# Moving the last PSUM copy of each group of four tiles ahead of the next group's first evictions, on ScalarE, in the attention mix stage

### What does this kernel compute?

```
attn = softmax(einsum('bhcn,bhdn->bhcd', q, k) * temperature)   # q, k normalised
out  = einsum('bhcd,bhdn->bhcn', attn, v)                       # v as blocks of 4x4 pixels
out  = from_blocks(out)
x    = x + conv1x1(out, proj_w)
```

### What was edited?

ScalarE's `turned_out` of a group's last tile (`i = 3`) used to come after the two `take` copies of the next group's first tile. Now it comes at the end of its own group, before those `take` copies. The separate call behind the loop goes. The other three tiles of a group keep their order, and TensorE's and VectorE's code is unchanged.

```diff
                         if i:
                             if i == 1 and not early:
                                 act.wait_ge(o_done, N * (j - 1))
                             turned_out(n - 1, s, i - 1)
-                        elif not first:
-                            turned_out(n - 1, 1 - s, NB - 1)
+                    turned_out(NB * j + NB - 1, s, NB - 1)
 
                 act.wait_ge(mixed_clear, 1)
                 group(0, 0, first=True, early=True)
@@
                     group(2 * i, 0)
                     group(2 * i + 1, 1)
-                turned_out(NB * GROUPS - 1, 1, NB - 1)
```

### Where does the old version spend its time?

How to read it: one execution, slowest core, us unless ns; L and a number is a source line. 1 busy time by engine, 2 the same in 40 slices (tenths; PEclk the granted TensorE clock), 3 DMA queues, 4 the chain that set the end, 5 groups by cost and what they waited for, 6 DMA issues and landing times. The chain is left out here.

```text
span 10243.5 us, 212145 instructions
## 1 busy us (share of the span) xinstructions
PE 9245.2 (90%) x72264; PEld 8908.1 (87%) x72264; DVE 7669.4 (75%) x15533; ACT 6279.9 (61%) x11047; POOL 2993.3 (29%) x4335
## 2 busy tenths in 40 slices
PE   3999999999999998999899999999999999999000
PEld 3999999999999997777699999999999999999000
DVE  8888888777777775666677777777899987777333
ACT  3777777777777774444466668999633346666000
POOL 0000000000000000000166666666666666666000
PEclk9999999999999998999999999999999999999555
DMA  8888887666666665999889886777666657777999
GB/s 268 169 169 168 168 171 144 131 129 133 136 131 135 135 131 144 292 288 292 232 193 201 198 199 190 220 208 218 206 209 220 205 186 197 201 199 188 376 432 394
DMA packets 770603, 2101.31 MB, mean 205 GB/s; under 512 B 58976, under 2 KB 633728, under 8 KB 674256
## 3 DMA queue, kind: packets, MB, share of 16 engines
q1 hardware_dynamic: 629824, 1744.21, 66.4%
q0 software_dynamic: 34304, 151.01, 5.8%
q10 hardware_dynamic: 106368, 204.76, 5.6%
HBM read 1344.55 MB, written 754.97 MB: 205 GB/s over the span
## 5 line engine op out<-in xcount | busy, mean ns | idle before, releaser
L1520 ACT CAST hi<-rough 112x256 fp32r<-112x256 f32 x4096 | 1666.3, 407 | 1414.1 <-DVE rough L1433 1365.9
L1353 PE MATMUL scan_ps<-hi,scan_high 112*112 112x256 f32 x12264 | 2126.0, 282 | 31.1 <-ACT hi L1520 31.1
L1433 DVE SCALAR_TENSOR_TENSOR rough<-scan_ps,scan_bias,lines 112x256 f32<-112x256 f32 x4086 | 2137.5, 523 | 18.3 <-issue 13.9
L1364 PE MATMUL scan_ps_low<-lo,scan_high 112*112 112x256 f32 x12264 | 2134.1, 283 | 0.9 <-POOL lo L1465 0.7
L1359 PE MATMUL scan_ps_low<-hi,scan_low 112*112 112x256 f32 x12264 | 2123.3, 282 | 0.0
L463 PE MATMUL conv_ps<-tap_low,x_high 128*128 128x432 f32 (+2 forms) x6144 | 1905.5, 310 | 0.0
L463 PE MATMUL conv_ps<-tap_high,x_low 128*128 128x432 f32 (+2 forms) x6144 | 1904.2, 310 | 0.0
L463 PE MATMUL conv_ps<-tap_high,x_high 128*128 128x432 f32 (+2 forms) x6144 | 1882.1, 306 | 10.7 <-DVE x_edge L659 7.3
L1353 PEld LDWEIGHTS scan_ps<-hi,scan_high 112*112 112x112 f32 x12264 | 1693.6, 176 | 32.4 <-ACT hi L1520 31.8
L1364 PEld LDWEIGHTS scan_ps_low<-lo,scan_high 112*112 112x112 f32 x12264 | 1684.9, 176 | 5.6 <-POOL lo L1465 2.3
L1359 PEld LDWEIGHTS scan_ps_low<-hi,scan_low 112*112 112x112 f32 x12264 | 1686.3, 176 | 0.0
(11 more groups left out here) (141 smaller groups left out, 11617.8 us busy)
## 6 DMA issues: line engine op xcount, KB each, us to landing
raw<-x SPq DMA_DIRECT2D x764, 256.0 KB, 4.9
d_rows<-lines SPq DMA_DIRECT2D x32, 3584.0 KB, 30.2
u_cols<-lines SPq DMA_DIRECT2D x64, 1792.0 KB, 13.1
r_cols<-lines SPq DMA_DIRECT2D x32, 3584.0 KB, 24.3
lines<-u_cols SPq DMA_DIRECT2D x31, 3584.0 KB, 16.5
lines<-r_cols SPq DMA_DIRECT2D x30, 3584.0 KB, 16.5
lines<-d_rows SPq DMA_DIRECT2D x30, 3360.0 KB, 15.6
v_blocks<-xs ACTq DMA_DIRECT2D x128, 768.0 KB, 4.5
```

Source lines behind the costliest of these rows:

```text
L1353: last = nc.tensor.matmul(ps[:, b, 0:LP], high[:, shift], hi[:, b, (k - 1) % 2, shift:shift + LP], start=shift == 0, stop=shift == 2)
L1364: last = nc.tensor.matmul(ps_low[:, b, 0:LP], high[:, shift], lo[:, b, shift:shift + LP], start=False, stop=shift == 2)
L1433: nc.vector.scalar_tensor_tensor(rough[:, b, k % 2], ps[:, b, 0:LP], bias, line(way, s, k % T, b, kept), ALU.add, ALU.add).then_inc(rough_ ...
L1520: nc.scalar.copy(hi[:, b, k % 2, 1:LP + 1], rough[:, b, k % 2]).then_inc(hi_ready[b], 1)
```

### What were the times without the change?

| | before |
|---|---|
| median of 3 executions | 10245.08 us (10238.18 to 10251.1) |
| profiled execution | 10245.08 us, span 10243.5 us |
| TensorE (PE) busy over the span | 9245.2 us (90%) |
| VectorE (DVE) busy | 7669.4 us (75%) |
| ScalarE (ACT) busy | 6279.9 us (61%) |
| first and last start of `turned_out` copies | 4012.9 and 5040.3 us |

### What was expected?

TensorE was taken to bound the stage; 63 boundary stalls of 1.1 us make 69 us, less a little for slack gained, about 68 us on 10245: 10313 us, between 10298 and 10329 us.

### Did it help?

The edit cost 0.52% of the run time.

| | before | after |
|---|---|---|
| median | 10245.7 us (10238.18 to 10254.05, 6 runs) | 10299.18 us (10296.98 to 10303.58, 6 runs) |
| ratio | | 1.0052, 95% interval 1.0039 to 1.0064 |
| profiled execution, span | 10243.5 us | 10300.5 us |
| TensorE busy over the span | 9245.2 us | 9250.3 us |
| first and last start of `turned_out` | 4012.9 and 5040.3 us | 4013.3 and 5100.1 us |

The change costs 53.5 us at the medians, 0.5%. From the first to the last `turned_out` it was 1027.4 us and is 1086.8 us: 59.4 us more in this stage, against 57.0 us that the whole span gained. The stage is where the time went; its 512 evictions, 256 copies of `t_ps` and 3072 matmuls of the products are the same in both traces.

What follows compares the result with a forecast made beforehand.

Steps and rivals of the forecast that it cites:

- What bounds the stage: In this stage TensorE sets the pace, busy 240.00 of 240 us; the DMA engines are as full but hardly waited for.
- The mechanism: At each group boundary ScalarE waits for the transposes, copies t_ps (1.01 us), then evicts (0.86 us), so TensorE's next products stall.
- Nothing wins the stall back: After a boundary TensorE is full for the rest of the group, so all 63 stalls of 1.1 us add up to 69 us.
- The slack of the evictions: Before the change, the two evictions of a_ps end at 4506.79 and the next products start at 4507.71: 0.92 us of slack.
- this restart: After the evictions TensorE restarts weight loads and passes semaphores: next products near 4508.8 after evictions end about 4508.71, give or take 0.15 us.
- The size of one stall: At each of 63 group boundaries the next products start near 4508.8 instead of 4507.71: 1.1 us, give or take 0.15.
- What was to come off: VectorE and the transfers gain slack, at most the few us of their waits, leaving about 68 of 69 us.
- The ways to another outcome: Full DMA engines set the pace, time stays near 10245 us (same: chance 0.04); or a lower granted clock makes it larger.

### Why was the prediction right, and which term it had too large?

**What bounds the stage: right.** The prediction said that TensorE sets the pace, with the DMA engines just as full but not waited for. TensorE was busy for 240 us of 240 before. In the changed kernel it stands idle for 11.9 us of 240, and that for ScalarE. With three quarters of the residual's reload left out of the changed kernel, the DMA share fell from 1.00 to 0.72 and the time did not fall (10305.25 us against 10299.18 us; the stage alone was 3.4 us shorter, of the 59.2 us that it had gained).

**The mechanism: right, and the main cause.** Moving the copy of `t_ps` (1024 elements, 1.01 us) ahead of the next group's two evictions of `a_ps` puts the transposes and this copy in series with the evictions, and the products after them need the evicted `a_ps`, which has one buffer. TensorE, which had no wait there, now stands idle for 0.85 us at each of the 63 group boundaries, waiting for ScalarE. A group went from 16.16 us to 17.08 us, and 0.92 us x 63 = 58 us, against 57.0 us that the profiled span gained and 53.5 us between the medians (40 to 66). Nothing wins the stall back, as the prediction said: the other three tiles of a group keep their 4.04 us. Three runs isolate it: the wait for the transposes alone, with the copy left behind the evictions, cost nothing measurable (ratio 1.0003, 0.9993 to 1.0012); with half of the copy ahead it was 24.5 us (15 to 38) and a gap of 0.44 us, with 31.2 us in the traced stage alone where the whole copy has 59.2 us; with the whole copy ahead on every tile, not one in four, it was 243.3 us (one run). One sum gives all of them: the wait shifts the evictions by 0.88 us (1.08 instead of 0.20 us after the first transpose), the copy by 0.91 us (half a copy by 0.50 us), and 0.87 us of it cost nothing (the 0.92 us between the evictions' end and the next products, less the 0.05 us in which TensorE starts). That leaves 0.92 us for the whole copy and 0.51 us for the half, where 0.92 and 0.50 us were measured, and next to nothing for the wait alone. By this sum the copy's 0.91 us alone would cost next to nothing too, which no run shows; it is wait and copy together that exceed the slack.

**The slack of the evictions: right but for 0.05 us.** The prediction gave them 0.92 us, from their end to the next products. The wait alone delayed them by 0.93 us (start 1.13 us instead of 0.20 us after the first transpose), and the products came 0.07 us later, so 0.86 us were free: TensorE starts 0.05 us after the evictions end, and this comes off the 0.92 us. The prediction had this restart as a term of its own.

**The size of one stall: too large, 1.1 us for 0.92 us.** The term was summed from the lengths of ScalarE's instructions laid end to end, plus a restart. The trace shows three smaller pieces. The evictions start 0.91 us after the copy of `t_ps` starts (4502.93 to 4503.84), although the copy is listed with 1.01 us: 0.10 us. The copy started 1.08 us after the transposes began, where 1.11 us had been taken: 0.03 us. (The prediction let the transposes end at 4506.77 us and a copy of 1.01 us end at 4507.85; the two make 4507.78, so 0.07 us stood in the sum without a name, and 0.04 us were measured between the modelled end and the copy.) And TensorE restarted 0.05 us after the evictions' end (4504.71 to 4504.76) where 0.09 us had been allowed: 0.04 us. Together 0.17 us, x 63 = 11 us. The 0.92 us lie just below the 0.95 us that the allowance of 0.15 us around 1.1 us let in. The range of the time had its lower edge at 10298 us, and the 10299.18 us lie 1 us inside, less than the runs of one kernel differ; the point estimate of 10313 us was 14 us too high. That the range held is partly luck.

The overlap could have been read beforehand: in the trace of the kernel before the two evictions together are listed with 0.86 us, while one has a median of 0.488 us, so the second starts 0.1 us before the first is through. By the Trainium skill, page "ScalarE: Activation LUTs", section "What ACT_TABLE_LOAD costs", back-to-back activations overlap by about 93 ns; the 0.10 us between these copies agree. The same section gives an activation with immediate scale and bias 186 ns plus 0.833 ns an element. Taken for this copy, that makes an estimate of 1039 ns for 1024 elements; the trace has 1012 ns, and the measurement decides.

**What was to come off: not shown, and too small to matter.** About 1 us was taken off because VectorE and the transfers gain slack. The wait of TensorE's weight loads for VectorE went from 2.5 us (2 times) to 1.2 us (once) in the stage, and VectorE's own wait for the reload from 80.2 us to 91.8 us, so the slack cannot be seen in it.

**The ways to another outcome: both ruled out.** No transfer hid the stall, as above, and the granted clock stayed at 1.00 (2.4 GHz) in the windows of the changed kernel from 4050 to 5030 us, with a stall of 0.85 us every 17 us, and in those of the kernel that has the stall on every tile, every 5 us.

### What carries over to other kernels?

When an engine that is only 47% busy (112 of 240 us) serves the bottleneck twice per tile, its program order matters more than its load: whatever frees the single buffer that the bottleneck needs next should come ahead of anything that waits for a later step of the same bottleneck, as soon as the two together exceed the slack. To price such a reorder, follow the chain from one start to the next start on each engine and subtract the slack that the released engine had; a wait that fits into the slack is free, and only what exceeds it is paid, once per repetition. The Trainium skill, page "Perfetto Trace Analysis", section "Optimizing Scalar/DVE Operations", says that where ScalarE isn't saturated but leaves bubbles on other engines, breaking instructions up may help; the run with the copy cut in two agrees, since with the second half put behind the evictions the bubble went from 0.85 to 0.44 us.

### What did the runs show of the hardware that was not expected?

- A copy of ScalarE holds the next one back by less than its listed length: 0.91 us for 1.01 us (1024 elements), 0.50 us for 0.58 us (512), 0.38 us for 0.49 us (the first of two evictions of 384, whose pair is listed with 0.87 us).
- A DMA busy share of 1.00 does not say that the transfers are the limit, nor how much they move: it read 1.00 at 293 and at 276 GB/s for the same bytes in more time, 0.98 at 233 to 239 GB/s with the stall on every tile, and 0.72 at 207 GB/s when three quarters of the reload were gone.
